# Ternary weight rounding moved to the transposed layout, ahead of the first FFN

### Which function is being tuned?

```python
# x [8, 512, 256]; w_in [1280, 256]; w_out [256, 256]; w_gate_up [2048, 256]; w_proj [256, 1024]
mod = (silu(c) @ wmod).reshape(8, 6, 1, 256)
sa, ca, ga, sb, cb, gb = (mod[:, i] for i in range(6))      # ga, gb: magnitude at least 0.25
h = layernorm(x) * (1 + ca) + sa
x = x + ga * attention(h, w_in, w_out)                      # gated recurrence in chunks of 64
h = layernorm(x) * (1 + cb) + sb
x = x + gb * ffn(h, w_gate_up, w_proj)

def ternary_quant(w, g=64):                                 # on w_gate_up and w_proj
    w = w.astype(bfloat16)
    w_g = w.reshape(-1, g)
    scale = clip(mean(abs(w_g), -1), 1e-08, None)
    w_hat = (clip(round(w_g / scale), -1, 1) * scale).reshape(w.shape)
    return w + (w_hat - w)                                  # each step in bfloat16

def ffn(x, w_gate_up, w_proj):
    gate, up = split(x @ ternary_quant(w_gate_up).T, 2)
    return rms_norm(silu(gate) * up) @ ternary_quant(w_proj).T
```

### What does the change do?

Each weight matrix is handled in units of 1024 columns: four units of w_gate_up and two of w_proj. TensorE transposes a unit's float32 weights into two PSUM banks, ScalarE rounds them to bf16 and takes the doubled magnitudes, TensorE multiplies those by a block matrix of 0.5/64, which leaves each group's mean on every row of the group, and ScalarE copies the means out. VectorE makes the ternary value and subtracts the weight; TensorE makes the last addition by two accumulating matmuls with the identity, and ScalarE stores the sum to wguT or wprojT. The units are placed in and between the projections of samples 0 and 1, and all are stored before the first FFN. The largest scale is now gathered by small matmuls, x[1] is loaded ahead of w_proj, and some steps on VectorE change places. Removed function bodies are left out of the diff; they stand in the kernel above.

```diff
         silu_g = late[:, NH:NH + 2]
         hid_ms, hid_rs = late[:, NH + 3, 0:NT], late[:, NH + 3, NT:2 * NT]
+        w_bf = hidden_all[:, 0].bitcast(bf16)
+        UNITS = (0, 2, 1, 3, 4, 5)
+        def unit_spaces(u):
+            n = UNITS[u]
+            if n < 4:
+                return [wraw[:, n * WUNIT + k * S:n * WUNIT + (k + 1) * S].bitcast(bf16) for k in range(2)]
+            return [wraw[:, WU + k * HID + (n - 4) * S:WU + k * HID + (n - 3) * S].bitcast(bf16) for k in range(2)]
+        wide = [unit_spaces(u) for u in range(6)]
+        wmag, wscale = [part[0] for part in wide], [part[1] for part in wide]
+        def unit_target(u, k):
+            n = UNITS[u]
+            if n < 4:
+                return wguT[:, k, 4 * n * P:4 * (n + 1) * P]
+            first = 4 * (n - 4) + 2 * k
+            return wprojT[:, first:first + 2, :].rearrange("p t d -> p (t d)")
         wmod_sb = ffn_in[:, :, :].rearrange("p a b -> p (a b)").rearrange("p (n m) -> p n m", m=6 * D)
         win = recur[:, :, :].rearrange("p a b -> p (a b)")[:, 0:NM * D].rearrange("p (m d) -> p m d", d=D)
         early = hidden_all[0:B, 1]
...
                          w_gate_up.rearrange("(n p) m -> p n m", p=P)).then_inc(wu_in, 16)
+            sp.dma_start(x_all[:, 1], x[1].rearrange("(n p) m -> p n m", p=P)).then_inc(x_in[1], 16)
             sp.dma_start(wraw[:, WU:].rearrange("p (n m) -> p n m", m=HID),
                          w_proj.rearrange("(n p) m -> p n m", p=P)).then_inc(wp_in, 16)
             sp.dma_start(wout[:, :, :], w_out.rearrange("(n p) m -> p n m", p=P)).then_inc(wout_in, 16)
-            for b in range(1, B):
+            for b in range(2, B):
                 sp.dma_start(x_all[:, b], x[b].rearrange("(n p) m -> p n m", p=P)).then_inc(x_in[b], 16)
...
             pool.affine_select(out=head_sum[:, :], in_=head_sum[:, :], compare_op=ALU.is_ge, fill=0.0,
                                base=HD - 1, pattern=[[HD, QH]], channel_multiplier=-1).then_inc(sel_ok, 1)
+            pool.wait_ge(sel_ok, 2)
+            pool.memset(block_mean[:, :], 0.0).then_inc(blocks_ok, 1)
+            for g in range(P // GROUP):
+                at = slice(g * GROUP, (g + 1) * GROUP)
+                pool.wait_ge(blocks_ok, g + 1)
+                pool.memset(block_mean[at, at], 0.5 / GROUP).then_inc(blocks_ok, 1)
+            pool.wait_ge(blocks_ok, 3)
             def inverse_std(k, b, tiles=slice(0, NT)):
                 pool.wait_ge(ln_stats[k], b + 1)
...
             inverse_std(0, 1)
             query_norm(0)
             clamp_gate(1)
-            mag_p = wtern_p[:, :].rearrange("p (g e) -> p g e", e=GROUP)
-            pool.wait_ge(large_p, 1)
-            pool.tensor_tensor(mag_p, mag_p, gscale[:, NG_U:].unsqueeze(2).to_broadcast([P, NG_P, GROUP]),
-                               ALU.mult).then_inc(large_p, 1)
             inverse_std(1, 0)
             query_norm(1)
             inverse_std(0, 2)
...
                                win_bank[j][:, :].rearrange("p (m c k) -> p m c k", c=NC, k=P),
                                ACT.Copy).then_inc(winhi_ok, 1)
+            def round_unit(u, banks):
+                act.wait_ge(wraw_ps, u + 1)
+                for k in range(2):
+                    act.activation(w_bf[:, u * WUNIT + k * S:u * WUNIT + (k + 1) * S], banks[k][:, :],
+                                   ACT.Copy).then_inc(wbf_ok, 1)
+                act.wait_ge(wbf_ok, 2 * u + 2)
+                act.activation(wmag[u], w_bf[:, u * WUNIT:(u + 1) * WUNIT], ACT.Abs, scale=2.0).then_inc(wmag_ok, 1)
+            def scale_unit(u, banks):
+                act.wait_ge(wmean_ps, u + 1)
+                for k in range(2):
+                    ins = act.activation(wscale[u][:, k * S:(k + 1) * S], banks[k][:, :], ACT.Copy)
+                ins.then_inc(wscale_ok, 1)
+            def store_unit(u):
+                act.wait_ge(wsum_ps, u + 1)
+                for k in range(2):
+                    ins = act.activation(unit_target(u, k), rows[k][:, :], ACT.Copy)
+                ins.then_inc(wT_ok, 1)
             def modulate_half(h, hh, hh_hi, now, done):
...
                         act.activation(q_sq[:, h], src, ACT.Square, scale=scale)
                         ins = act.activation(q_t[:, h], src, ACT.Copy, scale=scale)
                     ins.then_inc(proj_read, 1)
+                    if between is not None:
+                        between(n)
                     if f is not None and T2_AT - 1 <= n < T2_AT - 1 + NC:
                         if n == T2_AT - 1:
...
             act.wait_ge(cols_ok, 1)
             modulate1(0)
             mod_rows(1)
-            act.wait_ge(wu_in, 16)
-            for n in range(2):
-                w = weights(2 * n * NQ, 2 * NQ)
-                round_weights(wb[:, w], wraw[:, w], wbu_ok)
-            projections(0)
+            def first_units(n):
+                if n == 3:
+                    round_unit(0, rows)
+                elif n == 6:
+                    round_unit(1, rows)
+            def later_units(n):
+                if n == 0:
+                    store_unit(0)
+                elif n == 1:
+                    store_unit(1)
+                elif n == 2:
+                    round_unit(4, rows)
+                elif n == 3:
+                    scale_unit(4, rows)
+                elif n == 4:
+                    round_unit(5, rows)
+                elif n == 5:
+                    scale_unit(5, rows)
+                    act.wait_ge(cols_ok, 2 + NC + 1)
+                    take(now_f, cols_f, 0, nowf_ok)
+                elif n == 7:
+                    store_unit(2)
+                elif n == 8:
+                    store_unit(3)
+            projections(0, between=first_units)
             mod_rows(2)
-            act.wait_ge(wp_in, 16)
-            round_weights(wb[:, WU:], wraw[:, WU:], wbp_ok)
-            act.wait_ge(wbp_ok, 1)
-            act.wait_ge(gscale_ok, 4)
             query_ms(0)
-            doubled(wmag[:, weights(QUARTERS[0] * NQ, NQ)], weights(QUARTERS[0] * NQ, NQ))
-            modulate1(1)
-            spread_scales(QUARTERS[0])
+            scale_unit(0, ring[2:4])
+            scale_unit(1, ring[0:2])
+            round_unit(2, ring[2:4])
             act.wait_ge(wout_ps, 1)
             act.activation(woutT[:, :, :].rearrange("p c m -> p (c m)"), ring[0][:, :], ACT.Copy, scale=0.5).then_inc(woutT_ok, 1)
+            scale_unit(2, rows)
             query_widen(0)
-            for q in QUARTERS[1:]:
-                doubled(wmag[:, weights(q * NQ, NQ)], weights(q * NQ, NQ))
-                spread_scales(q)
-            doubled(wtern_p[:, :], slice(WU, WU + WP))
-            weight_banks(0, 1)
-            act.wait_ge(cols_ok, 2 + NC + 1)
-            take(now_f, cols_f, 0, nowf_ok)
-            projections(1, 0)
-            weight_banks(1, 2)
-            ffn(0, 1, 2, first=True)
+            modulate1(1)
+            round_unit(3, ring[2:4])
+            scale_unit(3, ring[0:2])
+            projections(1, 0, between=later_units)
+            store_unit(4)
+            store_unit(5)
+            ffn(0, 1, 2)
             with act.Fori(2, B - 1) as i:
                 projections(i, i - 1)
                 ffn(i - 1, i, i + 1)
...
             for j in range(3, 5):
                 win_low(j)
+            def ternary(u):
+                w, mag, scl = w_bf[:, u * WUNIT:(u + 1) * WUNIT], wmag[u], wscale[u]
+                dve.wait_ge(wscale_ok, u + 1)
+                link(dve.tensor_scalar(scl, scl, SCALE_MIN, None, ALU.max))
+                link(dve.tensor_tensor(mag, mag, scl, ALU.is_gt))
+                link(dve.tensor_tensor(mag, mag, scl, ALU.mult))
+                link(dve.scalar_tensor_tensor(mag.bitcast(i32), w.bitcast(i32), SIGNS, mag.bitcast(i32),
                                               ALU.bitwise_and, ALU.bitwise_or))
+                dve.tensor_tensor(mag, mag, w, ALU.subtract).then_inc(tern_ok, 1)
             def ffn_tiles(f, b=None, following=None, first=False):
                 for m in range(NH):
...
                         gate_half(b, m - 1)
                     if m == GW_AT and b is not None:
                         gate_weights(b)
-                    if first and m == 0:
-                        ternary_quarter(3)
                     if first and m == LN_AT:
                         first_ln(following)
-                    if first and m == WP_AT - 2:
-                        dve.wait_ge(large_p, 2)
-                        signed_ternary(wtern_p[:, :], slice(WU, WU + WP), wtern_p[:, :])
                     if m >= 1:
                         low(f, m - 1)
                     if following is not None and m == XN_AT:
...
                 dve.tensor_scalar(cols_f[:, :, 2 * NC + 2], hid_scale2[:, :], RMS_EPS, None, ALU.mult).then_inc(cols_ok, 1)
-            for n in range(2):
-                dve.wait_ge(wbu_ok, n + 1)
-                for q in range(2 * n, 2 * n + 2):
```

(200 more changed lines are left out.)

### What did one profiled run look like?

How to read it: one execution, slowest core, us unless ns; L and a number is a source line. 1 busy time by engine, 2 the same in 40 slices (tenths; PEclk the granted TensorE clock), 3 DMA queues, 4 the chain that set the end, 5 groups by cost and what they waited for, 6 DMA issues and landing times.

```text
span 443.7 us, 6876 instructions
## 1 busy us (share of the span) xinstructions
PE 390.8 (88%) x2309; PEld 242.0 (55%) x2309; DVE 377.1 (85%) x822; ACT 229.0 (52%) x367; POOL 111.5 (25%) x162
## 2 busy tenths in 40 slices
PE   2897357786999999999999999999999999989796
PEld 0543242442675568554955486538654775558355
DVE  3989999899987998889888988898889967996764
ACT  1688634653627652676247732765285527650540
POOL 1031813043040413133131413060506030412200
PEclk9899579898999999999999999999999999999999
DMA  7992020000010000100010001000100010000101
GB/s 277 371 301 95 0 95 2 1 0 0 1 35 15 0 1 1 47 0 0 0 47 0 0 0 47 0 0 0 47 0 0 0 44 7 0 1 0 49 0 48
DMA packets 13537, 17.02 MB, mean 38 GB/s; under 512 B 440, under 2 KB 12240, under 8 KB 13264
## 3 DMA queue, kind: packets, MB, share of 16 engines
q1 hardware_dynamic: 13520, 16.80, 11.1%
HBM read 12.59 MB, written 4.21 MB: 38 GB/s over the span
## 4 chain that ended last, share of the span: by engine, by line
PE 64%; DVE 24%; ACT 5%; issue 5%; DMA 1%; SPq 0%; DVEq 0%; ACTq 0%
PE ring L1075 18%; PE ring L1122 16%; PE rows L1145 11%; PE ring L1131 6%; PE ring L1105 6%; PE turn L1044 3%; DVE wraw L754 3%; PE rows L1085 2%; DVE hidden_all L761 2%; ACT hidden_all L497 2%; DVE gsum L828 1%; DMA recur<-in_L_attn_w_in_dram 1%; DVE stats L640 1%; DVE recur L712 1%; PE turn L1095 1%
## 5 line engine op out<-in xcount | busy, mean ns | idle before, releaser
L1122 PE MATMUL ring<-ffn_in,wguT 128*128 128x512 f16 x512 | 117.5, 382 | 14.9 <-DVE wraw L754 10.7
L1122 PEld LDWEIGHTS ring<-ffn_in,wguT 128*128 128x128 bf16 x512 | 48.9, 99 | 78.3 <-ACT wraw L491 12.7
L1075 PE MATMUL ring<-h_hi,win_hi 128*128 128x512 f16 x160 | 61.1, 382 | 1.0 <-DVE h_lo L671 0.9
L1075 PE MATMUL ring<-h_lo,win_hi 128*128 128x512 f16 x160 | 60.9, 381 | 0.0
L1075 PE MATMUL ring<-h_hi,win_lo 128*128 128x512 f16 x160 | 60.9, 381 | 0.0
L1145 PE MATMUL rows<-wprojT,hidden_all 128*128 128x256 bf16 x512 | 60.1, 273 | 0.7 <-DVE hidden_all L761 0.6
L491 ACT ACTIVATE wraw<-ring,now_f 128x512 f32<-128x512 f32 x64 | 43.9, 686 | 28.2 <-PE ring L1122 28.2
L754 DVE SCALAR_TENSOR_TENSOR wraw<-ring,now_f,wraw 128x512 f32<-128x512 f32 x64 | 47.5, 742 | 9.6 <-PE ring L1122 8.4
L1145 PEld LDWEIGHTS rows<-wprojT,hidden_all 128*128 128x128 f16 x512 | 49.3, 98 | 9.0 <-DVE hidden_all L761 3.5
L497 ACT ACTIVATE hidden_all<-wraw 128x512 f16<-128x512 f32 x64 | 40.0, 625 | 13.0 <-DVE wraw L754 13.0
L761 DVE TENSOR_TENSOR hidden_all<-wraw,hidden_all 128x512 f16<-128x512 f32 x64 | 44.8, 700 | 0.9
(11 more groups left out here) (172 smaller groups left out, 657.6 us busy)
## 6 DMA issues: line engine op xcount, KB each, us to landing
x_all<-in_L_attn_x_dram SPq DMA_DIRECT2D x8, 512.0 KB, 9.7
out_dram<-x_all SPq DMA_DIRECT2D x7, 512.0 KB, 2.9
wraw<-in_L_ffn_w_gate_up_dram SPq DMA_DIRECT2D x1, 2048.0 KB, 14.0
gates<-gate_rows_dram SPq DMA_DIRECT2D x2, 1024.0 KB, 5.7
ffn_in<-in_L_wmod_dram SPq DMA_DIRECT2D x3, 512.0 KB, 8.5
recur<-in_L_attn_w_in_dram SPq DMA_DIRECT2D x1, 1280.0 KB, 6.2
wraw<-in_L_ffn_w_proj_dram SPq DMA_DIRECT2D x1, 1024.0 KB, 15.8
out_dram<-x_all SPq DMA_DIRECT2D x2, 256.0 KB, 2.2
```

Source lines behind the costliest of these rows:

```text
L1075: mm = pe.matmul(ring[n % 4][:, :], w, r[:, h, :], start=(k == 0), stop=(k == 5))
L1122: mm = pe.matmul(ring[2 * ((m + 1) % 2) + which][:, :], wguT[:, h, at:at + P], r[:, h, :], start=(k == 0), stop=(k == 3))
```

### What were the times without the change?

| what | us |
|---|---|
| time, median of 3 runs (446.62 to 448.32) | 447.7 |
| the profiled execution: its time | 446.64 |
| the profiled execution: its span | 443.7 |
| TensorE matmuls busy | 390.8 (88%) |
| VectorE busy | 377.1 (85%) |
| ScalarE busy | 229.0 (52%) |
| GpSimd busy | 111.5 (25%) |

### What was predicted before the run?

VectorE bounds the kernel before, TensorE afterwards, through the first FFN's end: from 60, adding 3.5, 13, 11 and 21 starts it near 108; 17 more ends near 125 instead of 117.4, 8 us lost. Forecast 456 us, range 448 to 463.

### What happened to the run time?

The kernel now needs 3.9% more time.

The changed kernel takes 464.44 us (median of 4 runs, 463.51 to 467.24) against 447.16 us for the kernel before, 4 runs of each: a ratio of 1.039, 95% interval 1.035 to 1.044. It is slower, as forecast, by 17.3 us where 8 to 9 were forecast, and 1.4 us above the range of 448 to 463.

A forecast was written before the change was run, and what follows sets the result against it.

The forecast's parts named there:

- VectorE gains: VectorE loses group sums, last ternary additions, w_proj's three wide operations and one gate/up quarter in the FFN: about 7 us in all.
- holds the recurrence back: On VectorE, the peak of scales waits for the gather and delays the recurrence, so VectorE idles; no separate size given.
- all weights must be stored before the first FFN: Ahead of the FFN's first matmul, all weights must now be stored; a cost set against VectorE's gain, without its own size.
- The strongest way to the other side: Trips hide behind the projections, VectorE sets the FFN's start, its saved 7 us give 441 us; faster was given 0.13.
- 3.5 (output projection): TensorE's output projection after y is combined at about 60 us, before the first FFN: 3.5 us.
- 13 (ten groups): Ten groups of projections on TensorE before the first FFN: 13 us, with six matmuls of a group at 1.30 us.
- 11 (sums, turns, means, scales): TensorE's added sums, turns, means and gathered scales before the first FFN: about 11 us.
- 21 (waits): ScalarE trips that TensorE stands waiting for before the first FFN, most of them in project(1): about 21 us.
- 17 us forecast: The first FFN runs as the next one does, from 144.70 to 161.58, 17 us, ending near 125 instead of 117.4.

### Why was the prediction right in direction and too small in size?

The main cause of the slowdown is that TensorE stands waiting for ScalarE inside the projections of sample 1. Each step of a weight unit (turn, mean, sum) is placed right behind the projection group before it; ScalarE must first read that group, then round, scale or store, and TensorE, in its fixed order, starts no later group meanwhile. In the changed kernel TensorE waits 17.6 us there, all but 0.3 for ScalarE, against 5.6 in this stretch before, and the stretch from the first projection of sample 1 to the first FFN grows from 22.1 to 45.5 us, while the first FFN, freed of the weights, shortens only from 28.9 to 23.0. Of the 23.4 us that the stretch grew, 12.0 are waits; the other 11.4 are matmul time, 28.0 us instead of 16.4. With nothing changed but the order, so that at least one more group stands between most steps and their use, the waits fell to 4.4 us, the matmul time to 23.2 (at a granted clock of 1.00), the stretch to 27.7, and the kernel took 446.1 us, the same as before the change (ratio 0.9986, 0.9962 to 1.0009). So about 4.9 us of the growth were matmuls at the lower clock behind the waits, and at least 6.7 are the added matmuls, which stay in either order.

Fixed order is shown by one line of the changed kernel's chain: the group that starts at 80.33 us needs nothing of the mean that TensorE waits for until 79.95, and starts behind it. The Trainium skill, PSUM — Partial Sum Buffer, section "Engine vs sequencer instructions", says that matmuls start and complete in program order and that ScalarE's queue is strictly first in, first out. For TensorE the trace agrees in this place, by the 80.33 behind the 79.95.

Point by point:

- That VectorE gains (about 7 us were forecast) and that this doesn't help was right: its busy time fell by 10.6 us, and it stood 11.8 us waiting for the gathered scales.
- That this wait of VectorE "holds the recurrence back" was right and of little weight. With the gather taken away the decay of sample 1 started ten us earlier, the first FFN 1.7 us earlier, and the kernel took 461.8 us, 2.7 less, while TensorE's waits stayed at 17.6 us.
- That all weights must be stored before the first FFN was right, and a smaller part than it sounds: with w_proj's last two trips moved into the FFN it took 459.0 us, 5.5 less.
- The strongest way to the other side (the trips hide behind the projections, 441 us) is what another order comes near to: 446 us. The added matmuls remain on TensorE in it.

What failed is the size of two terms of the sum, not the mechanism. The first is TensorE's own time from the combined query at 60 us to the first FFN. The forecast was 60 + 3.5 (output projection) + 13 (ten groups) + 11 (sums, turns, means, scales) + 21 (waits) = 108.5, taken as 108. TensorE's own row of work and waits has 60.0 + 6.2 + 16.5 + 12.0 + 17.6 = 112.3, and the FFN starts at 112.41. The waits were 3.4 us shorter than forecast, which hid part of the error, and everything on TensorE was 7.2 us longer, mainly because it ran part of this at the lower clock: the output projection took 6.20 us, at a granted clock of 0.60 from 60 to 66.3 us, against 3.46 later in the same run, and three groups took 2.2 to 2.6 us against 1.31. The forecast took all durations from rows at full clock, though by its own count the engine was to stand still for 21 us of it. With extra matmuls in the waits the granted clock of 85 to 100 us rose from 0.54 to 1.00, and the kernel took 459.4 us, 5 less. The Trainium skill, TensorE: Matmul & The Clock Gate, section "HAM oscillation — how this bites in real kernels", describes such a fall back to half speed behind waits for DMA transfers. In this trace the waits were for ScalarE, and the granted clock behind them was 0.54.

The second is the first FFN: 17 us forecast, 23.0 measured. The 17 us were read between the wrong points. They end at the query spread (161.58 in the trace before), while the 117.42 that they were compared with is the second part of the down projection, which in the later step comes at 163.99, after 19.3 us. That is 2.4 us. In the chain of the kernel before:

```profile
163.99 2.14 PE rows L1145 x18
```

The other 3.7 us are the first tile and its query sums at the lower clock (5.25 us against 3.41), and the statistics of sample 2's layer norm, which VectorE does inside this FFN alone (about 1.8).

The reordered kernel gains nothing over the one before because what leaves the first FFN comes back in the projections: its FFN is 7.6 us shorter, and its stretch of projections 5.6 us longer (6.7 more matmul time, 1.2 less waiting) and begins 1.6 us later. What stays open: this later start (the same code up to there began the stretch between 66.7 and 68.8 us in the traces of the other runs), and whether an order exists that wins.

### What carries over to other kernels?

A step that makes two engines hand a buffer to each other is priced by the round trip in the program order of both, not by its busy time: put at least one independent piece of work between asking and using. Before trusting a sum of durations, see at which clock each row ran, and read both ends of a compared stretch at the same instruction. A long wait of another engine (here VectorE's 11.8 us) is not a cause until taking it away moves the end.

### What did the runs show of the hardware?

The granted clock fell behind stretches of waits, and not in the same place in every run. In the changed kernel it was 1.00 from 67 to 85 us, where TensorE was busy 9.43 of 18 us, and 0.54 in the 15 us behind that. With extra matmuls (13.74 of 18 us busy) it stayed at 1.00 there, and a fall came later, inside the FFN, behind a wait of 2.6 us: it was 0.76 from 122 to 129 us, and 24 matmuls took 7.03 us instead of 5.34. That the extra matmuls brought this later fall about is not shown: without the gather and without extra matmuls the same 24 matmuls took 7.03 us too, and in the changed kernel they took 5.34 behind the same wait of 2.6 us. So matmuls that fill waits won back the slow stretch ahead (4.4 us up to the first FFN), and not all that the traces show at the lower clock.
